# GpSimd adds columns 12 to 14 as one group, VectorE only column 15, and result copies wait for the store two tiles back

### What is the reference?

```python
xn = _layernorm(x, axis=-1)
x = x + attn(xn, ...) + ffn(xn, ...)

def ffn(hidden_states, ...):
    topk_idx, topk_weight = _gate(hs, gate_weight, e_score_correction_bias)   # 6 of 16 experts a row
    comb = jnp.zeros((T, E), hs.dtype).at[jnp.arange(T)[:, None], topk_idx].add(topk_weight)
    for e in range(E):
        g = hs @ gate_proj[e].T          # 256 -> 176
        u = hs @ up_proj[e].T
        out = out + comb[:, e:e + 1] * ((jax.nn.silu(g) * u) @ down_proj[e].T)
    return out + jax.nn.silu(hs @ shared_gate_w.T) * (hs @ shared_up_w.T) @ shared_down_w.T

def attn(xn, ...):
    ...
    att = jnp.concatenate([x1, x2], axis=-1) @ proj_w + proj_b
    normed = (att - mu) * lax.rsqrt(var + EPS) * ln_w + ln_b
```

### What was edited?

`OWN` becomes six groups of six, and columns 12, 13 and 14 become one group, whose six results GpSimd adds itself (768 elements a partition). VectorE adds only column 15 (256 elements). The wait for the landing of every second wide gather of VectorE's groups is gone, and so is VectorE's separate loop over groups before column 14. The copy of a result into its buffer, one of four, now waits for the store of the result two tiles back (`LAG`) instead of four (`YRING`); what a gather waits for follows from it: the copy of the result two tiles behind the last one needed, instead of four. The first eight transposes of the attention come three tiles later.

```diff
--- before.py
+++ after.py
@@ -53,6 +53,8 @@
 PACED = 40
 YRING = 4
 
+LAG = 2
+
 WINDOW_OPS = (41, 41, 41, 41)
 AHEAD = 11
 SENT_BY = 32
@@ -110,7 +112,7 @@
 
 ATTX_AT = {40: ((0, 0),), 41: ((0, 1),), 42: ((0, 2),), 43: ((0, 3),), 44: ((1, 0),), 45: ((1, 1),), 46: ((1, 2),), 47: ((1, 3),),
            65: ((2, 0),), 66: ((2, 1),), 67: ((2, 2),), 68: ((2, 3),), 84: ((3, 0), (3, 1)), 85: ((3, 2), (3, 3))}
-TRANSPOSES_AT = {50: (0,), 51: (1,), 52: (2,), 53: (3,), 54: (4,), 55: (5,), 56: (6,), 57: (7,),
+TRANSPOSES_AT = {53: (0,), 54: (1,), 55: (2,), 56: (3,), 57: (4,), 58: (5,), 59: (6,), 60: (7,),
                  87: (8, 9), 88: (10, 11), 89: (12, 13), 90: (14, 15)}
 
 WEIGHTS_AT = 48
@@ -126,10 +128,10 @@
 
 
 
-GROUPS = ((0, 3), (3, 5), (5, 7), (7, 9), (9, 12), (12, 14), (14, 15), (15, 16))
+GROUPS = ((0, 3), (3, 5), (5, 7), (7, 9), (9, 12), (12, 15), (15, 16))
 WIDE = 3
 FETCHES = tuple((first, last, k) for first, last in GROUPS for k in range(TOP))
-OWN = 5 * TOP
+OWN = 6 * TOP
 FEW, PLACES = 4, 7
 NEEDS_AT = 34
 
@@ -599,7 +601,7 @@
             def stored(first, last):
 
                 for c in range(first, last):
-                    need = pool.value_load(needs[0:1, c:c + 1], min_val=YRING + 1, max_val=NT + YRING)
+                    need = pool.value_load(needs[0:1, c:c + 1], min_val=LAG + 1, max_val=NT + LAG)
                     pool.wait_ge(needs_ok, 1)
 
                     pool.wait_ge(y_sb, need)
@@ -627,9 +629,6 @@
                     pool.wait_ge(own_added, before + 1)
                 else:
                     pool.wait_ge(added, before - OWN + 1)
-                if n > OWN and n % 2 == 0 and last - first > 1:
-
-                    pool.wait_ge(got[place_of(n - 1)], 16 * fetched(n - 1))
                 for c in range(first, last):
                     o, there = c * KEEP + k, (c - first) * H
                     nc.gpsimd.indirect_dma_start(places[place_of(n)][:, there:there + H], None, xs_dram,
@@ -752,9 +751,9 @@
                 if t + 2 in EXP_AT and t:
                     act.wait_ge(y_sb, t)
                 act.wait_ge(yt_ps, t + 1)
-                if t >= YRING:
-
-                    act.wait_ge(put[t % YRING], 16 * (t // YRING))
+                if t >= LAG:
+
+                    act.wait_ge(put[(t - LAG) % YRING], 16 * ((t - LAG) // YRING + 1))
                 elif t == 0:
 
                     act.wait_ge(qkv_ps, QKV_JOBS)
@@ -816,9 +815,9 @@
                         columns(t + 2)
                 late_step(t)
 
-            for t in range(NT - YRING, NT):
+            for t in range(NT - LAG, NT):
                 act.wait_ge(put[t % YRING], 16 * (t // YRING + 1))
-                act.wait_ge(y_sb, t + YRING)
+                act.wait_ge(y_sb, t + LAG)
                 nc.scalar.activation(idle[:, :], lane_f[:, :], ACT.Copy).then_inc(y_sb, 1)
             for i in range(len(OUT_CHUNKS)):
                 store_out(act, i, 1, out_act)
@@ -1403,7 +1402,7 @@
                 do(nc.vector.tensor_scalar(until_i[:, :], until_i[:, :], 7, None, ALU.logical_shift_right))
                 yield
                 settle()
-                nc.vector.tensor_scalar(until, until_i[:, :], YRING + 1.0, None, ALU.add).then_inc(until_ok, 1)
+                nc.vector.tensor_scalar(until, until_i[:, :], LAG + 1.0, None, ALU.add).then_inc(until_ok, 1)
                 for _ in range(5):
                     yield
                 dve.wait_ge(until_ps, 1)
@@ -1572,9 +1571,9 @@
                 if t:
                     dve.wait_ge(y_sb, t)
                 dve.wait_ge(yt_ps, t + 1)
-                if t >= YRING:
-
-                    dve.wait_ge(put[t % YRING], 16 * (t // YRING))
+                if t >= LAG:
+
+                    dve.wait_ge(put[(t - LAG) % YRING], 16 * ((t - LAG) // YRING + 1))
                 nc.vector.tensor_copy(y_s[:, t % YRING, :], ps_y[:, t % 2 * 2 * H:t % 2 * 2 * H + H]).then_inc(y_sb, 1)
 
             Zt = Z.rearrange("p (t c) -> p t c", c=C)
@@ -1699,9 +1698,6 @@
                 if t >= NORM_AT:
                     next(late)
             assert next(heads, None) is None
-            for n in range(OWN + sums.value(), len(FETCHES)):
-                if FETCHES[n][0] < GROUPS[-2][0]:
-                    add_results(n)
             for _ in late:
                 pass
             for n in range(OWN + sums.value(), len(FETCHES)):
```

### What did one profiled run look like?

How to read it: one execution, slowest core, us unless ns; L and a number is a source line. 1 busy time by engine, 2 the same in 40 slices (tenths; PEclk the granted TensorE clock), 3 DMA queues, 4 the chain that set the end, 5 groups by cost and what they waited for, 6 DMA issues and landing times.

```text
span 479.6 us, 7415 instructions
## 1 busy us (share of the span) xinstructions
PE 412.8 (86%) x1983; PEld 318.3 (66%) x1983; DVE 359.8 (75%) x573; ACT 227.4 (47%) x613; POOL 276.1 (58%) x251
## 2 busy tenths in 40 slices
PE   6599968899899999998998999886889999999500
PEld 6498957779866777776676766654657777767400
DVE  2638872187789999999999999999996123358591
ACT  3542433222646544664577664553445754465300
POOL 2620246575377777872000007889898888888662
PEclk9558998899999999999999999997999999999955
DMA  7999944547745666676732336553545897464573
GB/s 192 341 350 380 413 186 143 207 175 269 243 151 184 196 211 210 188 217 187 229 113 82 114 92 175 155 148 102 155 138 153 216 230 204 134 165 143 153 204 88
DMA packets 65958, 91.56 MB, mean 191 GB/s; under 512 B 8448, under 2 KB 57344, under 8 KB 65664
## 3 DMA queue, kind: packets, MB, share of 16 engines
q1 hardware_dynamic: 54144, 63.02, 42.4%
q0 software_dynamic: 9216, 25.96, 18.3%
q10 hardware_dynamic: 2560, 2.10, 1.6%
HBM read 43.48 MB, written 47.57 MB: 190 GB/s over the span
## 4 chain that ended last, share of the span: by engine, by line
PE 62%; DVE 21%; issue 6%; DMA 3%; ACT 3%; SPq 2%; POOL 1%; DVEq 1%; POOLq 0%; ACTq 0%
PE gate L991 21%; PE ps_y L1014 15%; PE ps_y L1007 4%; DVE prod L1109 4%; PE up L981 4%; PE ps_y L946 3%; DVE qkv L1109 3%; DVE sc L1109 3%; PE misc L852 3%; PE misc L886 2%; PE gate L924 2%; PE up L924 2%; PE misc L1052 2%; DVE inter_s L1554 2%; SPq L432 1%
## 5 line engine op out<-in xcount | busy, mean ns | idle before, releaser
L991 PE MATMUL gate<-wrec,xgT 128*128 x444 | 153.3, 468 | 9.5 <-DVE inter_s L1554 7.2
L593 POOL DMA_INDIRECT xs_dram<-xrow,slot_i x96 | 106.2, 1106 | 56.2 <-DMA xs_dram<-xrow,slot_i 30.3
L635 POOL DMA_INDIRECT gat<-xs_dram,slot_i x68 | 74.5, 1095 | 85.0 <-issue 79.5
L1014 PE MATMUL ps_y<-wrec,interT 88*128 x444 | 115.1, 382 | 0.1
L991 PEld LDWEIGHTS gate<-wrec,xgT 128*128 128x128 f32 x444 | 76.1, 191 | 38.0 <-issue 14.1
L1554 DVE SCALAR_TENSOR_TENSOR inter_s<-gate,xg,gate_s 128x176 f32<-128x176 f32 x111 | 43.5, 393 | 50.2 <-ACT gate_s L741 47.9
L1014 PEld LDWEIGHTS ps_y<-wrec,interT 88*128 88x128 f32 x444 | 76.0, 191 | 6.8 <-issue 0.6
L741 ACT ACTIVATE gate_s<-gate 128x176 f32<-128x176 f32 x111 | 35.2, 317 | 77.4 <-PE gate L991 77.2
L761 ACT ACTIVATE y_s<-ps_y 128x256 f32<-128x256 f32 x107 | 41.0, 383 | 54.4 <-PE ps_y L1014 49.0
L1007 PEld LDWEIGHTS ps_y<-ident,inter_s 128*88 128x88 f32 x222 | 26.8, 124 | 40.6 <-issue 19.5
L1007 PE MATMUL ps_y<-ident,inter_s 128*88 128x128 f32 x222 | 42.7, 274 | 7.8 <-DVE y_s L1578 5.8
(11 more groups left out here) (228 smaller groups left out, 651.3 us busy)
## 6 DMA issues: line engine op xcount, KB each, us to landing
xg<-xs_dram SPq DMA_DIRECT2D x111, 136.0 KB, 2.6
xs_dram<-y_s SPq DMA_DIRECT2D x111, 128.0 KB, 2.1
xs_dram<-zrow SPq DMA_DIRECT2D x1, 9384.0 KB, 33.9
wrec<-wexp SPq DMA_DIRECT2D x14, 608.0 KB, 15.2
xs_dram<-zrow SPq DMA_DIRECT2D x14, 408.0 KB, 3.8
xn_dram<-xrow SPq DMA_DIRECT2D x8, 256.0 KB, 3.7
qkv<-xn_dram SPq DMA_DIRECT2D x8, 256.0 KB, 4.5
xs_dram<-xrow,slot_i POOLq DMA_INDIRECT x96, 2.9
```

The lines of the kernel that those rows point to most:

```text
L593: nc.gpsimd.indirect_dma_start(xs_dram[0:DONE[max(d for d in DONE if d <= c)] * P, :], bass.IndirectOffsetOnAxis(slot_i[:, o:o + 1], 0), x ...
L635: nc.gpsimd.indirect_dma_start(places[place_of(n)][:, there:there + H], None, xs_dram, bass.IndirectOffsetOnAxis(slot_i[:, o:o + 1], 0)).t ...
L991: last = nc.tensor.matmul(guA[t % 2][:, 0:2 * I], xgT[:, t % 2, k * P:(k + 1) * P], wrec[:, bass.ds(record + k * 2 * I, 2 * I)], start=(k ...
L1014: last = nc.tensor.matmul(ps_y[:, t % 2 * 2 * H:t % 2 * 2 * H + H], interT[:, t % 2, k * P:(k + 1) * P], wrec[0:HALF, bass.ds(record + KT ...
```

### How long did it take before?

| | us |
|---|---|
| time, median of 3 (lowest to highest) | 485.24 (483.81 to 487.7) |
| profiled execution: its time | 481.33 |
| profiled execution: its span | 479.6 |
| TensorE busy (share of the span) | 412.8 (86%) |
| VectorE busy | 359.8 (75%) |
| GpSimd busy | 276.1 (58%) |
| ScalarE busy | 227.4 (47%) |

### What did the forecast say?

GpSimd's queue was taken to set the end: from 429 its 44.2 us end at 473, slow gathers add 1, moving the profiled end 2 to 3 us to about 482. Expected time 487.0 us, between 481.5 and 492.0.

### Did it help?

The kernel now needs 1.4% more time.

The changed kernel takes 492.18 us (median of 10, 489.52 to 499.17) against 485.07 us for the kernel before: 1.0138 times as long, 95% interval 1.0106 to 1.0169, so about 6.7 us or 1.4% slower. The ratios leave out executions in a slower state of the chip, and the difference of the medians of all executions is 7.1 us. The median lies 0.2 us above the range of the prediction; 1.0138 times the kernel before (491.8 us) lies just inside it. The profiled execution has a span of 489.0 us (479.6 before). These two executions took 491.06 and 481.33 us, 1.1 and 3.7 us less than their medians, so the traces show a difference of 9.4 us, about 2.5 more than the times do.

What follows compares the result with a forecast made beforehand.

Steps and rivals of the forecast that it cites:

- That GpSimd's queue decides: Kernel's end: GpSimd's own order sets it, running to 471.0 us before landing, add and stores; TensorE is through at about 451.
- The length of the tail without disturbance: GpSimd from column 12 on: six rounds of 5.45 us, two of 3.24 and four single gathers of 1.26, 44.2 us.
- The slow gathers: Gathers beside VectorE's last large operations take up to 1.77 instead of 0.95 us, adding another 1 us.
- GpSimd's three waits in the tail: GpSimd's waits of 1.28, 2.85 and 1.80 us in the tail of the kernel before go away.
- The earlier start: First gathers need two results fewer: GpSimd starts 5.7 us earlier and would reach column 12 at 423.7 instead of 429.37.
- The wait for column 14: The one group of columns 12 to 14 waits for result 99, copied at 427.44, so GpSimd starts it at 429.
- The way to slower that the prediction called the strongest: Column 14 ends near tile 104, GpSimd starts the group at about 437, kernel 494 us; no separate chance given.
- The copies' wait for the store two tiles back: In the tile loop it costs little: a store lands in 2.1 us, two tiles take 5.
- The sum: Whole kernel: 487.0 us expected; faster by over 1% 0.14, within 1% 0.62, slower by over 1% 0.24.

### Why was the prediction right and where it was wrong?

**Main cause.** The changed kernel is 1.4% slower (492.18 against 485.07 us) because GpSimd's queue sets the end, and the change put six adds of 768 elements into it. With these six adds given back to VectorE and all else as changed, the kernel took 481.86 us; with the six adds cut to 16 elements, 482.74. In the trace, GpSimd's adds between its first gather of column 12 and its last gather (this stretch is called the tail) rise from 3.65 to 15.49 us, and the tail from 40.70 to 51.58.

**That GpSimd's queue decides: right.** The prediction had GpSimd's own order decide, and TensorE with time to spare. The last gather moved from 470.07 to 479.52 us and the span by 9.4; from its start to the end 9.5 us pass in both kernels. With the six adds cut to 16 elements the next gather starts right behind each, 0.23 us in place of 1.82; that is 9.5 us over six, and the kernel took 9.4 us less.

**The length of the tail without disturbance: right.** The prediction counted 44.2 us for eight adds and 24 gathers, thus 42.9 to the start of the last one. With VectorE's late large operations made small, it measured 42.64. The count had one slip: a single gather and an add were booked at 3.24 us, where such rounds take 2.95 (468.17 to 471.12), 0.6 us too much for the two.

**The slow gathers: the step that failed.** The prediction allowed 1 us for gathers that run beside VectorE's last large operations. It was some 9: with those operations made small the changed kernel's tail fell from 51.58 to 42.64 us, the issue of 24 gathers from 31.09 to 23.06. The kernel before paid less for them: 40.70 to 35.94 us with the same cut. GpSimd had 11.9 us of idle time in its tail, the changed kernel has 5.95, and a gather that waits anyway stands beside less of an operation of VectorE. That the waits hid the rest is read from the timelines and these sums; no run varies the waits alone. The prediction took GpSimd's three waits in the tail of the kernel before (1.28, 2.85 and 1.80 us) as gain. They went, but slower gathers took 4.99 of these 5.95 us; the prediction kept the disturbance at the size it had beside the waits.

How the two engines meet can be read from the changed kernel's timelines, GpSimd and then VectorE:

```profile
453.55 2.76 POOL L616 TENSOR_TENSOR yacc<-yacc,spare 128x768 f32<-128x768 f32 x1
456.46 1.76 POOL L634 DMA_INDIRECT gat<-xs_dram,slot_i  x1
...
452.74 1.90 DVE L1620 TENSOR_TENSOR yacc<-yacc,qkv 128x1024 f32<-128x1024 f32 x1
454.56 2.83 DVE L1108 TENSOR_TENSOR qkv<-qkv,prod 128x1024 f32<-128x1024 f32 x1
```

VectorE's add runs to 454.64; GpSimd's add, begun at 453.55, ends 1.67 us after that, about one undisturbed add of 1.82. VectorE's next operation, usually 1.22 us, is in its record from 454.56 but ends at 457.39, 1.08 us after GpSimd's add (456.31). The gather recorded from 456.46 ends 0.83 us after that operation, at 458.22. Each stands until the other is through: they take turns.

The change also moved one of these meetings. VectorE's last add of the normalised attention waits until GpSimd has added columns 12 to 14, and then stands beside the next gather, the one of 474.06 that takes 2.65 us instead of 0.95:

```profile
473.99 1.88 DVE L1620 TENSOR_TENSOR yacc<-yacc,qkv 128x1024 f32<-128x1024 f32 x1 [15.34 <-POOL yacc L616]
```

The Trainium skill, SBUF — State Buffer, section "SBUF: two separate sides", says that a VectorE operation with two SBUF inputs and a GpSimd operation that reads SBUF take one shared pair of ports as an exclusive lock for a whole instruction. The trace agrees in these four records. The same page, section "Who interferes with whom", reports a probe in which a `tensor_tensor` on VectorE did not stall a DMA issued by GpSimd; here the indirect gathers, which read their indices from SBUF, are stalled by it (2.48 us beside it, 0.96 with it cut), and the measurement decides. By the lock the cost of a gather depends on what VectorE runs beside it, and a price read in a stretch with idle time is too low for one without.

**The earlier start: half wrong.** The prediction let GpSimd start 5.7 us earlier and keep all of it. The first gather came 5.04 us earlier, as the copy that it then waited for was 0.66 us later than in the kernel before (279.15 for 278.49), and 1.43 us of it were left at column 12. GpSimd's work on columns 0 to 2 took 37.03 us instead of 34.75, and that on columns 5 and 6 took 27.77 instead of 26.63: started earlier, more of it lies beside VectorE's attention (gathers of up to 2.34 us there, 0.95 once the attention is over). The kernel before with only the waits moved to two tiles back took 483.57 us, a ratio of 0.998 with 1 in its interval.

**The wait for column 14: wrong, but without weight.** The prediction had GpSimd at column 12 at 423.7 us and held there until 429 by a last needed tile of some 98. It came at 427.94, with 0.16 us of idle time, so the results needed were copied by then. The way to slower that the prediction called the strongest, column 14 complete only near tile 104 and a kernel of 494 us, did not happen; the kernel became slower by a term booked at 1 us. With too early an arrival and too long a wait, the start came out near 429 by two errors that cancel.

**The copies' wait for the store two tiles back: right in that it costs the kernel little.** Three copies waited, 5.7 us in all, 0.7 us of it from 280 us on, and the tile loop lost 1.35 us at the first, where the prediction saw room between a store of 2.1 us and two tiles of 5. The end does not hang on the tile loop. The new groups and GpSimd's adds alone, without that wait and with the transposes in their old places, have the same long tail (51.09 us) and took 494.54 us.

**The sum.** The prediction gave the most chance (0.62) to a change within 1% and 0.24 to one slower by over 1%, its middle was 487.0 us, and the time came out at the top of the range (482 for the end of the profiled span was forecast, 489.0 measured). The direction of the sum was right, its size too small by the term of the slow gathers.

**What stays open.** The moved transposes were never tried by themselves; they are in the kernel of 481.86 us in which VectorE adds again, so they are not the loss. Why that kernel is 0.6% faster than the kernel before was not split up. The tile loop's last copy starts 2.2 us later in the changed kernel (453.86 for 451.65); the five profiled kernels with the two-back wait take 14.8 to 15.8 us from the copy of result 59 to that of result 64, where the three without it take 13.3. That VectorE is held up by GpSimd's earlier adds there is an argument, not shown. TensorE is through 25 us before the last gather in any case.

### What carries over to other kernels?

When an engine's queue sets the end, moving work into it costs its full length, even if another engine then stands idle (VectorE for 15.3 us here, while the kernel became 1.4% slower): give the add to the engine that waits, and keep the queue that issues the gathers for gathers. Before moving work to GpSimd, look at what VectorE runs in the same stretch, since here its operations with two inputs and GpSimd's gathers and adds took turns. Price an instruction on the critical queue from a stretch in which that queue has no idle time, and don't book an earlier start as gain if the engine then works beside a heavier neighbour.

### What did the runs show of the hardware?

The issue of one gather on GpSimd takes 0.95 us, and 2.46 to 2.65 us when it starts beside a VectorE add with two inputs of 1024 fp32 elements, which takes 1.9 us by itself; it ends about 0.84 us after that add. The prediction booked 1 us for this over the whole tail; it was 8 us over the 24 gathers.

An add of 768 fp32 elements a partition took 1.82 us on GpSimd and 0.95 us on VectorE, 1.9 times as long. The Trainium skill, GPSIMD Engine Reference, section "3.1 Elementwise — side-by-side cycle accounting", gives 1.96 for an add of 2048 elements; the trace agrees.
